# Opening feed-forward tiles apart from their gating, with TensorE two tiles ahead

**Profile.** One profiled execution on the slowest core, in us unless ns is written; L12 is line 12 of the kernel. 1 busy time (PEld: TensorE's weight loads), 2 busy tenths in 40 slices (PEclk: granted clock), 3 DMA queues, 4 the chain that ended last, 5 costly groups with the idle time before them and its releaser, 6 DMA issues.

```text
span 1541.4 us, 35984 instructions
## 1 busy us (share of the span) xinstructions
PE 1484.1 (96%) x15036; PEld 1117.4 (72%) x15036; DVE 1185.2 (77%) x2635; ACT 998.1 (65%) x1426; POOL 990.8 (64%) x507
## 2 busy tenths in 40 slices
PE   6899999999999999999999999999999999999978
PEld 4587777775667777786567777778566777777745
DVE  5888888846888888864788888884678888887255
ACT  5678888864157788874317888776514877787321
POOL 1589999951058988993008899997102899888400
PEclk9999999999999999999999999999999999999989
DMA  8122232211012222221002122221100122220000
GB/s 275 68 60 82 84 94 65 81 26 46 1 50 62 75 59 58 65 64 58 1 1 70 58 69 60 84 63 29 58 1 25 59 83 66 71 59 17 10 1 13
DMA packets 85235, 87.46 MB, mean 57 GB/s; under 512 B 58704, under 2 KB 76336, under 8 KB 85072
## 3 DMA queue, kind: packets, MB, share of 16 engines
q1 hardware_dynamic: 79504, 79.65, 17.4%
q10 hardware_dynamic: 5568, 5.51, 1.3%
HBM read 70.46 MB, written 1.84 MB: 47 GB/s over the span
## 4 chain that ended last, share of the span: by engine, by line
PE 49%; POOL 31%; ACT 7%; DVE 7%; issue 4%; DMA 1%; SPq 1%; DVEq 0%; ACTq 0%
POOL p_hl L465 18%; PE sc_ps L1035 17%; PE o_ps L1120 13%; PE sc_ps L1096 9%; POOL keys L454 5%; POOL keys L458 5%; ACT p_f L568 4%; PE a_ps L1035 4%; POOL o_hl L469 3%; DVE sc_ps L851 3%; PE a_ps L1070 2%; DMA w<-in_wo 1%; DVE o_f L833 1%; ACT keys L520 1%; PE o_ps L1070 1%
## 5 line engine op out<-in xcount | busy, mean ns | idle before, releaser
L465 POOL TENSOR_TENSOR p_hl<-p_f,p_hl 125x896 f16<-125x896 f32 x384 | 719.6, 1892 | 370.7 <-ACT p_f L568 370.6
L1120 PEld LDWEIGHTS o_ps<-keys,p_hl 125*128 125x128 f16 x9216 | 530.6, 98 | 84.2 <-POOL p_hl L465 17.0
L1120 PE MATMUL o_ps<-keys,p_hl 125*128 125x129 f16 (+3 forms) x9216 | 563.0, 213 | 4.8 <-POOL p_hl L465 1.7
L1096 PE MATMUL sc_ps<-q_all,keys 128*125 128x448 f16 x2304 | 531.1, 355 | 7.6 <-ACT p_f L568 7.6
L851 DVE SCALAR_TENSOR_TENSOR sc_ps<-sc_ps,mask_c,shift_b 125x896 f32<-125x896 f32 x384 | 444.4, 1158 | 75.5 <-PE sc_ps L1096 64.5
L563 ACT ACTIVATE p_hl<-sc_ps 125x896 f16<-125x896 f32 x384 | 352.2, 917 | 197.9 <-DVE sc_ps L851 195.2
L794 DVE CUSTOM_DVE_ANT_0 xn<-a_ps,mask_b 128x500 f32<-128x500 f32 x609 | 396.2, 673 | 36.0 <-PE a_ps L1070 32.8
L1096 PEld LDWEIGHTS sc_ps<-q_all,keys 128*125 128x125 f16 x2304 | 297.5, 137 | 114.4 <-ACT p_f L568 12.1
L568 ACT ACTIVATE p_f<-sc_ps 125x896 f32<-125x896 f32 x384 | 351.3, 915 | 13.5 <-POOL p_hl L465 13.5
L1070 PE MATMUL a_ps<-keys,q_all 128*128 128x500 f16 x609 | 222.9, 375 | 10.5 <-ACT keys L520 5.0
L690 ACT ACTIVATE p_f<-sc_ps 128x448 f32<-128x448 f32 x56 | 30.5, 544 | 183.0 <-PE sc_ps L1035 183.0
(11 more groups left out here) (136 smaller groups left out, 1249.1 us busy)
## 6 DMA issues: line engine op xcount, KB each, us to landing
ct_f<-in_ctxT SPq DMA_DIRECT2D x32, 750.0 KB, 4.2
c_f<-in_ctx SPq DMA_DIRECT2D x32, 750.0 KB
mask_u<-in_maskT SPq DMA_DIRECT2D x32, 187.5 KB
q_all<-in_wqT SPq DMA_DIRECT2D x4, 512.0 KB, 7.7
w<-in_wo SPq DMA_DIRECT2D x2, 1024.0 KB, 14.2
p_f<-in_x ACTq DMA_DIRECT2D x4, 448.0 KB, 3.7
xg<-in_x ACTq DMA_DIRECT2D x4, 448.0 KB, 3.9
out<-xg ACTq DMA_DIRECT2D x4, 448.0 KB, 3.2
```

Source lines behind the costliest of these rows:

```text
L465: nc.gpsimd.tensor_tensor(p_hl[0:SP, k % NPB, 1, :], p_f[0:SP, k % 2, :], p_hl[0:SP, k % NPB, 0, :], ALU.subtract).then_inc(p_ready, 1)
L1096: mm = nc.tensor.matmul(sc_ps[k % 2][0:SP, a, 0:HALF], ct[u][kp][:, keys_k], q_all[:, b % GB, qp, a * HALF:(a + 1) * HALF], start=n_pass = ...
L1120: mm = nc.tensor.matmul(o_ps[:, bank, at:at + c1 - c0], p[:, q], cv[u][0:SP, k, c + c0:c + c1], start=k == 0 and t in (0, 3) and n == 0, s ...
```

**Old kernel.**

| what | before |
|---|---|
| time, median of three runs | 1541.28 us |
| time of the profiled execution | 1543.18 us |
| span of the profile | 1541.4 us |
| TensorE matmuls busy | 1484.1 us (96%) |
| VectorE busy | 1185.2 us (77%) |
| ScalarE busy | 998.1 us (65%) |
| GpSimd busy | 990.8 us (64%) |
| one tile to the next, group 0 (middle tiles) | 4.19 us |
| one tile to the next, last group (middle tiles) | 3.77 us |
| TensorE idle before `hidden(2)` in groups 0 to 2, each | 1.24 us |
| silu of tile 0 ends, first matmul of `hidden(2)` in group 0 | 378.67 us, 382.39 us |

**Reference program.**

```python
x = x + tanh(g_xattn) * cross_attention(layernorm(x), ctx)      # 16 heads, 8 KV heads, 1500 keys
def ffn(X):                                                      # X = layernorm(x), token by token
    scores = sigmoid(X @ gate_w.T)
    _, idx = top_k(scores + router_bias, 2)                      # 2 of 8 experts
    w = scores at idx, divided by their sum
    gate_full = zeros(T, 8) with w at idx
    h = silu(X @ W1[e]) * (X @ W3[e])                            # 176 hidden columns for each expert
    shared = (silu(X @ sw1) * (X @ sw3)) @ sw2                   # 352 hidden columns, not gated
    return sum over e of gate_full[:, e] * (h[e] @ W2[e]) + shared
x = x + tanh(g_ffn) * ffn(layernorm(x))
```

**Patch.** On VectorE the first product of a tile (`open_tile`) no longer stands directly before its own gate. Tile 0 is opened before the gates are split (`g_hi`, `g_t`), and tile j + 1 is opened behind the gate of tile j and ahead of the split of tile j. Gated tiles keep their opened product in `v_f[:, 0]`, so the opening of a tile waits for the gate of the one before. TensorE makes `hidden(j + 2)` at the head of iteration j, where before it made `hidden(j + 1)`; it waits there for the opening of tile j, where before it waited for that of tile j - 1. The semaphore `h_step`, which counted three steps, becomes three semaphores. The instructions themselves and their numbers stay.

```diff
@@ -274,7 +274,9 @@
         h_full = sem("h_full")
         e_full = sem("e_full")
         silu_ready = sem("silu_ready")
-        h_step = sem("h_step")
+        h_in = sem("h_in")
+        h_gated = sem("h_gated")
+        h_hi_ready = sem("h_hi_ready")
         h_ready = sem("h_ready")
         h_used = sem("h_used")
         y_ready = sem("y_ready")
@@ -686,7 +688,7 @@
                 for j in range(NH):
                     act.wait_ge(h_full, g * NH + j + 1)
                     if j >= 2:
-                        act.wait_ge(h_step, (g * NH + j - 2) * 3 + 1)
+                        act.wait_ge(h_in, g * NH + j - 1)
                     nc.scalar.activation(s_f[:, j % 2, :], sc_ps[j % 2][:, 0, 0:GT], ACT.Silu, scale=1 / WS
                                          ).then_inc(silu_ready, 1)
                 if has_next:
@@ -958,6 +960,29 @@
                 s.then_inc(gate_ready, 1)
                 if has_next:
                     queries(g + 1, range(H - 2, H))
+
+                def value(j):
+
+                    return v_f[:, 1 if j < N_GATED else (j - N_GATED) % 2, :]
+
+                def open_tile(j):
+
+                    n = g * NH + j
+                    dve.wait_ge(silu_ready, n + 1)
+                    if j < N_GATED:
+                        if j >= 1:
+                            dve.wait_ge(h_gated, g * N_GATED + j)
+                        nc.vector.tensor_tensor(v_f[:, 0, :], sc_ps[j % 2][:, 1, 0:GT], s_f[:, j % 2, :], ALU.mult
+                                                ).then_inc(h_in, 1)
+                    else:
+                        if j == N_GATED:
+                            dve.wait_ge(h_gated, g * N_GATED + N_GATED)
+                        else:
+                            dve.wait_ge(h_ready, n - 1)
+                        nc.vector.scalar_tensor_tensor(value(j), sc_ps[j % 2][:, 1, 0:GT], 1 / WS, s_f[:, j % 2, :],
+                                                       ALU.mult, ALU.mult).then_inc(h_in, 1)
+
+                open_tile(0)
                 dve.wait_ge(g_full, g + 1)
                 nc.vector.tensor_copy(g_hi[:, :], a_ps[0:64, 0, 0:GT]).then_inc(g_ready, 1)
                 dve.wait_ge(g_ready, g * 2 + 1)
@@ -973,24 +998,24 @@
                 for j in range(NH):
                     n = g * NH + j
                     turns(TURNS_AROUND[j][0])
-                    dve.wait_ge(silu_ready, n + 1)
+                    if j < N_GATED:
+                        dve.wait_ge(h_in, n + 1)
+                        dve.wait_ge(e_full, g * N_GATED + j + 1)
+                        if j >= 1:
+                            dve.wait_ge(h_ready, n)
+                        nc.vector.scalar_tensor_tensor(value(j), v_f[:, 0, :], 1 / WS, o_ps[:, 0, 0:GT],
+                                                       ALU.mult, ALU.mult).then_inc(h_gated, 1)
+                    if j < NH - 1:
+                        open_tile(j + 1)
+                    if j < N_GATED:
+                        dve.wait_ge(h_gated, g * N_GATED + j + 1)
+                    else:
+                        dve.wait_ge(h_in, n + 1)
                     if j >= 2:
                         dve.wait_ge(h_used, n - 1)
-                    if j < N_GATED:
-                        nc.vector.tensor_tensor(v_f[:, 0, :], sc_ps[j % 2][:, 1, 0:GT], s_f[:, j % 2, :], ALU.mult
-                                                ).then_inc(h_step, 1)
-                        dve.wait_ge(h_step, n * 3 + 1)
-                        dve.wait_ge(e_full, g * N_GATED + j + 1)
-                        nc.vector.scalar_tensor_tensor(v_f[:, 1, :], v_f[:, 0, :], 1 / WS, o_ps[:, 0, 0:GT],
-                                                       ALU.mult, ALU.mult).then_inc(h_step, 1)
-                    else:
-                        dve.wait_ge(h_ready, n)
-                        nc.vector.scalar_tensor_tensor(v_f[:, 1, :], sc_ps[j % 2][:, 1, 0:GT], 1 / WS, s_f[:, j % 2, :],
-                                                       ALU.mult, ALU.mult).then_inc(h_step, 2)
-                    dve.wait_ge(h_step, n * 3 + 2)
-                    nc.vector.tensor_copy(h_hl[:, j % 2, 0, 0:GT], v_f[:, 1, :]).then_inc(h_step, 1)
-                    dve.wait_ge(h_step, n * 3 + 3)
-                    nc.vector.tensor_tensor(h_hl[:, j % 2, 1, 0:GT], v_f[:, 1, :], h_hl[:, j % 2, 0, 0:GT],
+                    nc.vector.tensor_copy(h_hl[:, j % 2, 0, 0:GT], value(j)).then_inc(h_hi_ready, 1)
+                    dve.wait_ge(h_hi_ready, n + 1)
+                    nc.vector.tensor_tensor(h_hl[:, j % 2, 1, 0:GT], value(j), h_hl[:, j % 2, 0, 0:GT],
                                             ALU.subtract).then_inc(h_ready, 1)
                     turns(TURNS_AROUND[j][1])
                 if has_next:
@@ -1253,14 +1278,14 @@
                     pe.wait_ge(q_ready, (g + 1) * H + H)
                     hidden(1)
                 for j in range(NH):
-                    if 1 <= j < NH - 1:
-                        pe.wait_ge(h_step, (g * NH + j - 1) * 3 + 1)
-                        hidden(j + 1)
+                    if j < NH - 2:
+                        pe.wait_ge(h_in, g * NH + j + 1)
+                        hidden(j + 2)
                     turns(TURNS_AROUND[j][0])
                     if j == 0:
                         pe.wait_ge(g_ready, g * 2 + 2)
                     else:
-                        pe.wait_ge(h_step, (g * NH + j - 1) * 3 + 2)
+                        pe.wait_ge(h_gated, g * N_GATED + min(j, N_GATED))
                     if j < N_GATED:
                         nc.tensor.matmul(o_ps[:, 0, 0:GT], expand_sb[:, j * 128:(j + 1) * 128], g_t[:, :],
                                          start=True, stop=True).then_inc(e_full, 1)
```

**Effect.** Slower: a run takes 1.6% more time than it did.

The changed kernel takes 1567.18 us (median of four runs, 1565.02 to 1568.27) against 1541.43 us before, measured beside it: a ratio of 1.0164, with a 95% interval from 1.015 to 1.0177. It is 25.7 us slower. The profiled execution took 1566.27 us, its span is 1564.5 us, 23.1 us more than the span before. The kernel before was timed 17 more times beside the experiments, with a median of 1542.63 us (1541.05 to 1543.31); against these the loss is 24.6 us.

A forecast was written before the change was run, and what follows sets the result against it. A closed VectorE-TensorE loop of 4.62 us was to bound middle tiles instead of TensorE's 4.19. Losses of 3 x 5.9 + 2.2 = 20 us, taken as 19, gave 1560 us, with 1554 to 1565 holding it 8 times in 10.

The forecast's parts named there:

- TensorE was full in the middle tiles and could only lose: Groups 0 to 2, feed-forward tiles: TensorE busy 15.00 of 15.00 us, 4.19 us per tile; the change removes none of its work.
- The sum of the loop: Middle tiles of groups 0 to 2: closed loop of 4.62 us per turn, where 3.97 us had hidden behind 4.19.
- The mis-sized term: In the loop's sum for the middle tiles: 0.65 us for the gate, between the masked maximum's following step and the opening.
- What a group pays: Groups 0 to 2: each feed-forward stage, head and tail followed through, ends about 5.9 us later.
- 3.9 us for nine tiles: Middle tiles of each of groups 0 to 2: the loop costs 0.43 us for each of nine tiles.
- 0.7 for the head: Group head: early opening of tile 0 removes 1.24 us TensorE idle; hidden(3) then waits about 1.95 us.
- The last group: No maxima there: loop 4.06 us against 3.77, 2.9 us for ten tiles; tail gives 0.7 back, leaving 2.2 us.
- the looseness of the tails: Group tails: hidden(13) already done, VectorE's chain with shift rows bounds the rest; loosest part, so 19 us instead of 20.
- The way to the other side: TensorE stays every middle tile's limit; only head and tail idle goes, 3 x 1.2 + 2: 1536 us; faster by over 0.2%: 0.04.

**Why the prediction was wrong in size and right in direction.**

**The main cause of the 25.7 us.** The change put the gate of a tile into a closed loop between VectorE and TensorE: the hidden products of tile j + 2 wait for the opening of tile j, the opening waits for the gate of tile j - 1, and the gate for a matmul that stands behind the hidden products of tile j + 1. In groups 0 to 2 one turn of that loop takes 4.70 us, while TensorE's own work for a tile is 4.19 us; in the last group 4.13 us against 3.77. With TensorE put back to one tile ahead, which breaks the loop and leaves VectorE's order, the kernel took 1538.04 us; with TensorE two tiles ahead but the opening put before the gate, 1544.25 us; as changed, 1567.18 us. With the gate done twice, 0.54 us more on VectorE, each tile took 0.53 us longer although VectorE was idle for 1.20 us in it. A smaller part is the lead itself: at the end of each of groups 0 to 2 TensorE waits 1.7 and 0.9 us, where it had waited 1.0 and 0.2.

**That TensorE was full in the middle tiles and could only lose: right.** It had been busy for 15.00 of 15.00 us; after the change it was for 13.99, with the same matmuls.

**The sum of the loop: right in kind, 0.08 us short, and this is the step that failed.** The prediction saw the loop and gave one turn 4.62 us: 2.68 from the first hidden matmul to the masked maximum, 0.61 to the gate, 0.65 to the opening, 0.62 for it and 0.06 until TensorE starts. Measured were 2.69, 0.60, 0.72, 0.62 and 0.06, and 4.70 from tile to tile. The mis-sized term is the 0.65 us from gate to opening. It was read from the kernel before, between the opening and the gate of one tile, and carried over to another pair of operations, gate to next opening, with other waits. With the two waits of the opening in the other order the step was 0.65 us and the tile 4.63 us, as the sum had it. The swap took 0.70 us off each of groups 0 to 2, ten openings at 0.07. So about 0.08 us for each of nine tiles, and as much for two turns at the head, make 0.9 us of a group.

**What a group pays: 5.9 us forecast, 6.95 measured.** The forecast's parts that can be followed are 3.9 us for nine tiles and 0.7 for the head (a wait of 1.95 us less one of 1.24); the other 1.3 us have no row behind them. At the head, the first tiles of a group, the waits were seen rightly: TensorE's 1.24 us before hidden(2) went, and 1.96 us before hidden(3) came. The nine tiles lost 0.51 us each, 4.6 us together. The two waits at the tail cost 1.4 us more than before. Of the 1.05 us that the forecast lacked, 0.9 is the loop's missing 0.08 us; the small rest stays open.

**The last group: 2.2 us forecast, 2.18 measured, and partly by luck.** Its ten tiles lost 0.36 us each and not 0.29, about 0.7 us more than forecast. Against that stands something the prediction did not have: TensorE's clock, at 0.50 when the group's hidden products begin, came back sooner, and the first two hidden products took 6.56 us instead of 7.11.

**The total.** The sum was 20 us, and 19 was taken, with the looseness of the tails as the reason for less; no row stood behind that, and the tails did not bear it out. The traces show 23.1 us. So the forecast of 1560 us should have been about 1564.5, inside its range of 1554 to 1565; the measured 1567.18 is outside. The 6.7 us between the 19 taken and the 25.7 measured are 2.6 from the mis-sized step in three groups, 0.5 from the rest in them, 1.0 from the rounding, and 2.6 that the two profiles do not show.

**The last 2.6 us.** The medians lie 25.7 us apart, the two profiled spans 23.1. The profiled execution of before took 1543.18 us, above all its timed runs (1539.73 to 1542.88), and that of after 1566.27 us, in the lower half of its runs (1565.02 to 1568.27). The ratio's interval, 1.015 to 1.0177, is 23.1 to 27.3 us and holds both. The 17 further runs of the kernel before have a median of 1542.63 us, 1.2 us above that of the four, so part of the 2.6 us may lie in which runs stood beside the change. In two other kernels (the gate done twice, the two waits swapped) the first opening came 1.9 us sooner than in this profile although the code up to there is the same. That difference arises in the first 33 us of the launch: one and the same VectorE step starts at 33.18 us in the changed kernel's profile and at 31.30 and 31.36 in these two. Just before it TensorE waits for weights loaded from `in_wo`, 2.59 us against 1.35 and 1.50. A scatter of this size between executions is wide enough for the rest; what sets it was not tried, and that part stays open. A range that ended 5 us above the forecast had no room for the mis-sized term, the rounding and this scatter together.

**The way to the other side, TensorE staying the limit in every middle tile and 1536 us: it did not come, but what it described exists.** That needs the opening outside the gate's loop. With the opening awaited a whole tile later the kernel took 1538.04 us against 1542.63 before it, a ratio of 0.9973 (0.9963 to 0.9984).

**What to carry to other kernels.**

Here an engine was sent further ahead, but what it waits for came to lie behind its own newest work. When a change makes a producer wait for a younger step, write down the closed loop of waits through both engines, add its durations, and compare the sum with the busiest engine's work for one turn: here 4.70 us against 4.19, and the operation that was moved into the loop, the gate, is what tipped it. Idle time on an engine inside such a loop is no room: a further 0.54 us there cost 0.53. And ask what the lead is worth without the loop: two tiles ahead with the opening before the gate took 1544.25 us, one tile ahead 1538.04 (about 1.5 us of the difference is TensorE's clock, which in the latter came back sooner in the last group).

When such a sum decides the size, take each step between two operations with the waits that it will have; 0.07 us missed in it came back some 40 times. And widen the range by what executions of the same kernel differ, here up to 3.6 us (1539.73 to 1543.31 for the kernel before).

**What the runs showed of the hardware that was not expected.**

The order in which a VectorE instruction waits for two semaphores was worth 0.07 us here, where it follows closely on the operation that sets one of them. Gate to opening took 0.72 us with the wait for silu first and the wait for the gate last, and 0.65 us with the two swapped, in one run, in which an opening with its waits in the old order still took 0.72; the operations were the same, and the silu was done by then (in the changed kernel's middle tiles it ended about 1 us before the opening started: 410.86 plus 0.54 us against 412.39). The Trainium skill, "Perfetto Trace Analysis", section "Identifying Dependency Chains", says that an instruction that waits on several engines may get a separate semaphore instruction ahead of it for the further waits. The measured 0.07 us fits a wait of that kind standing alone in front of the operation, but its place in the queue was not traced.

Back to back, two VectorE operations of 0.62 us with no wait between them started 0.54 us apart (the gate done twice, 402.44 and 402.98), and with a wait of the second for the first 0.65 us apart (the two waits swapped, 404.71 and 405.36). So waiting for the engine's own last operation costs 0.11 us here, for operations of 448 columns of f32. The Trainium skill, "Vector Engine (DVE) Microarchitecture Reference", section "Measured stream behaviour on trn2", gives 1.0417 ns for each column and about 75 ns for each instruction; an estimate from that page is 448 x 1.0417 + 75 = 542 ns, and the 0.54 us measured without a wait agrees. The Trainium skill, "Perfetto Trace Analysis", section "Per-engine timelines", says that the time in which a finished instruction's semaphore update becomes visible lies outside the span that the profiler shows, which agrees with a start 0.03 us after the end of the operation before (404.71 + 0.62 and 405.36).
